# Expert-choice routing on four partitions per row, token lists alone, and gate weights carried in the gathered rows

### Which function is being tuned?

```python
x = x + attention_a(layernorm(x))
x = x + ffn(layernorm(x))
x = x + attention_b(layernorm(x))
x = x + ffn(layernorm(x))

def ffn(x, gate_w, w1, w2):              # 8 experts, hidden size 512
    n, t, d = x.shape                    # 4, 1024, 128
    k = 2 * t // 8                       # 256 tokens for each expert of each sequence
    probs = softmax(einsum('ntd,de->nte', x, gate_w)).transpose(0, 2, 1)
    g, m = top_k(probs, k)               # 32 rows (sequence, expert) of 1024 probabilities
    h = gelu(einsum('nekd,edf->nekf', x[m], w1))
    h = einsum('nekf,efd->nekd', h, w2)
    out = zeros(n * t, d).at[flat(m)].add(g[..., None] * h)
    return out.astype(bfloat16)
```

### What does the change do?

The probabilities (`pairs`) are laid out by quarters, and two transposes on TensorE turn them so that each of the 32 rows lies on 4 partitions of 256 tokens each (`key`). The search keeps its 15 rounds of three tries (four in the first), but a try is now one number per partition: VectorE compares 128x256 elements and adds them up in the same instruction (`accum_out`), and one matmul with `same` adds the four quarters. Ranks come from two running sums (`tensor_tensor_scan`) and the matrix `earlier`; two transposes bring the slots back. Only token numbers are moved into lists, by VectorE alone. The gate weights go into 8 more columns of the normalized rows in DRAM (544 bytes each), written by GpSimd, and come back with the gathered rows, which are kept longer (6 buffers for 4). ScalarE normalizes two of the four sequences. TensorE's loops over rounds and sequences are written out.

```diff
+ROW = P + E
...
+        pairs = sb("pairs", [P, HALVES, QUARTERS, ROWS])
+        key = sb("key", [P, SPAN])
+        tries, found = sb("tries", [P, 1 + TRIES]), sb("found", [P, 2 + TRIES])
+        reached, cnt = sb("reached", [P, 1 + TRIES, SPAN], F16), sb("cnt", [P, 1 + TRIES], F16)
+        above, equal, order, taken, rank = (sb(n, [P, SPAN], F16) for n in ("above", "equal", "order", "taken", "rank"))
+        whole, coarse, fine = sb("whole", [P, T * ROWS]), sb("coarse", [P, T * ROWS], F16), sb("fine", [P, T * ROWS], F16)
+        is_coarse, moved = (sb(n, [P, B, T * E, COARSE], F16) for n in ("is_coarse", "moved"))
+        is_fine = sb("is_fine", [P, B, T * E, FINE], F16)
...
+        psL, psC, psK = (ps(n, [P, 512]) for n in ("psL", "psC", "psK"))
+        lists = psL[:, 0:GROUPS * QUARTERS * COARSE].rearrange("p (g q c) -> p g q c", g=GROUPS, q=QUARTERS)
...
+        def by_tile(ap, b):
+            return ap.rearrange("p h q (b e) -> p b q h e", b=B)[:, b]
...
+                need(sp, s_gates, B)
                 for b in range(B):
-                    sp.wait_ge(s_xs, ONE + (b + 1) * T)
-                    sp.dma_start(xn_tiles[:, b * T:(b + 1) * T, :], xs[b % 2][:]).then_inc(s_xn[b % 2], 16)
-                for i in range(2):
-                    sp.wait_ge(s_xn[i], ONE + 16 * B // 2)
+                    xs_done(sp, b)
+                    sp.dma_start(xn_tiles[:, b * T:(b + 1) * T, :], xs[:, b * T:(b + 1) * T, :]).then_inc(s_xn, 16)
+                need(sp, s_xn, 16 * B)
...
-                def count(mask, k=0):
...
+                need(pe, s_pairs, 1)
+                for h in range(HALVES):
+                    last = pe.transpose(psK[:, h * P:(h + 1) * P], pairs[:, h].rearrange("p q r -> p (q r)"), w["ident"][:])
+                last.then_inc(s_key, 1)
+                counted = 0
+                for n in range(rounds):
+                    k = TRIES + (1 if n == 0 else 0)
+                    counted += k
+                    need(pe, s_cnt, counted)
+                    pe.matmul(psC[:, 0:k], w["same"][:], cnt[:, 0:k], start=True, stop=True).then_inc(s_count, 1)
+                need(pe, s_cnt, counted + 2)
+                pe.matmul(psC[:, 0:1], w["same"][:], cnt[:, 0:1], start=True, stop=False)
+                pe.matmul(psC[:, 0:1], w["earlier"][:], cnt[:, 1:2], start=False, stop=True).then_inc(s_count, 1)
+                need(pe, s_cnt, counted + 3)
+                pe.matmul(psC[:, 8:9], w["earlier"][:], rank[:, SPAN - 1:SPAN], start=True, stop=True).then_inc(s_count, 1)
+                need(pe, s_slot, 1)
+                for h in range(HALVES):
+                    last = pe.transpose(psK[:, h * P:(h + 1) * P], slot[:, h * P:(h + 1) * P], w["ident"][:])
+                last.then_inc(s_back, 1)
+                for b in range(B):
+                    need(pe, s_moved, b + 1)
                     for g in range(E // QUARTERS):
                         for t in range(T):
                             rows = slice(t * E + g * QUARTERS, t * E + (g + 1) * QUARTERS)
-                            group = bass.ds(b * (E // QUARTERS) + g, 1)
-                            last = pe.matmul(lists[:, group].rearrange("p a q k c -> p (a q k c)"),
-                                             is_fine[:, bass.ds(b, 1), rows, :].rearrange("p a r f -> p (a r f)"),
-                                             moved[:, bass.ds(b, 1), rows].rearrange("p a r k c -> p (a r k c)"),
+                            last = pe.matmul(lists[:, b * (E // QUARTERS) + g].rearrange("p q c -> p (q c)"),
+                                             is_fine[:, b, rows, :].rearrange("p r f -> p (r f)"),
+                                             moved[:, b, rows, :].rearrange("p r c -> p (r c)"),
                                              start=(t == 0), stop=(t == T - 1))
                     last.then_inc(s_listed, 1)
...
             @block.gpsimd
             def _(pool):
-                pool.wait_ge(s_pairs, ONE + 1)
...
+                need(pool, s_pairs, 1)
                 for b in range(B):
-                    pool.wait_ge(s_coarse, ONE + b + 1)
-                    for k in range(1, COLS):
-                        move(nc.gpsimd, b, k).then_inc(s_moved, 1)
+                    nc.gpsimd.tensor_scalar(xs[:, b * T:(b + 1) * T, P:ROW].rearrange("p (q h) e -> p q h e", h=HALVES),
+                                            by_tile(pairs[:], b), 1.0 / WS, None, op0=ALU.mult).then_inc(s_gates, 1)
...
+                def norm_x(b):
+                    need(act, s_shift, 1)
+                    for t in range(T):
+                        i = b * T + t
+                        nc.scalar.activation(xs[:, i, 0:P], net.x[:, i, :], ACT.Identity, bias=shift[:, i:i + 1],
+                                             scale=rstd[:, i:i + 1]).then_inc(s_xs[b % 2], 1)
...
+                norm_x(1)
+                xT_high(0)
+                xT_high(1)
+                norm_x(3)
+                xT_high(2)
+                xT_high(3)
...
+                need(dve, s_key, 1)
+                done.step(nc.vector.tensor_copy(key[:], psK[:, 0:SPAN]))
+                settle()
+                steps = w["steps"]
+                reach = found[:, 0:1]
+                def probe(n, scale, add):
+                    k = TRIES + (1 if n == 0 else 0)
+                    at = 0 if n == 0 else 1
+                    first = 0 if n == 0 else 1 + TRIES * n
+                    done.step(nc.vector.tensor_scalar(tries[:, at:at + k], steps[:, first:first + k], scale, add,
+                                                      op0=ALU.mult, op1=ALU.bypass if add is None else ALU.add))
                     settle()
+                    for i in range(k):
+                        nc.vector.tensor_scalar(reached[:, i, :], key[:], tries[:, at + i:at + i + 1], 0.0, op0=ALU.is_ge, op1=ALU.add,
+                                                accum_out=cnt[:, i:i + 1]).then_inc(s_cnt, 1)
+                    need(dve, s_count, n + 1)
+                    done.step(nc.vector.scalar_tensor_tensor(found[:, 1:1 + k], psC[:, 0:k], float(CAP), tries[:, at:at + k],
+                                                             ALU.is_ge, ALU.mult))
                     settle()
+                    done.step(nc.vector.reduce_max(reach, found[:, 0:1 + k], AX_X))
                     settle()
+                probe(0, base[:], None)
+                for n in range(1, SCALES):
...
+                for n in range(SCALES, rounds):
+                    probe(n, unit[:], reach)
+                nc.vector.tensor_scalar(above[:], key[:], reach, 0.0, op0=ALU.is_gt, op1=ALU.add,
+                                        accum_out=cnt[:, 0:1]).then_inc(s_cnt, 1)
+                nc.vector.tensor_scalar(equal[:], key[:], reach, 0.0, op0=ALU.is_equal, op1=ALU.add,
+                                        accum_out=cnt[:, 1:2]).then_inc(s_cnt, 1)
+                need(dve, s_cnt, TRIES * rounds + 3)
+                done.step(nc.vector.tensor_tensor_scan(order[:], equal[:], equal[:], 0.0, ALU.add, ALU.max))
+                need(dve, s_count, rounds + 1)
+                done.step(nc.vector.tensor_scalar(room[:], psC[:, 0:1], -1.0, float(CAP), op0=ALU.mult, op1=ALU.add))
+                settle()
+                done.step(nc.vector.scalar_tensor_tensor(taken[:], order[:], room[:], equal[:], ALU.is_le, ALU.mult))
+                settle()
+                done.step(nc.vector.tensor_tensor(taken[:], taken[:], above[:], ALU.add))
+                settle()
+                nc.vector.tensor_tensor_scan(rank[:], taken[:], taken[:], 0.0, ALU.add, ALU.max).then_inc(s_cnt, 1)
+                need(dve, s_count, rounds + 2)
+                nc.vector.scalar_tensor_tensor(slot[:], rank[:], psC[:, 8:9], taken[:], ALU.add, ALU.mult).then_inc(s_slot, 1)
+                need(dve, s_back, 1)
...
+                done.step(nc.vector.tensor_scalar(whole[:], psK[:, 0:T * ROWS], 1.0 / FINE, -0.5 - 0.5 / FINE, op0=ALU.mult, op1=ALU.add))
                 settle()
                 done.step(nc.vector.tensor_scalar(whole[:], whole[:], ROUND, None, op0=ALU.add))
                 settle()
-                done.step(nc.vector.tensor_scalar(whole[:], whole[:], -ROUND, None, op0=ALU.add))
...
+                done.step(nc.vector.tensor_scalar(coarse[:], whole[:], -ROUND, None, op0=ALU.add))
+                settle()
+                done.step(nc.vector.scalar_tensor_tensor(fine[:], coarse[:], -float(FINE), psK[:, 0:T * ROWS], ALU.mult, ALU.add))
+                settle()
+                def where(out, part, first, b):
                     n = out.shape[3]
                     return nc.vector.tensor_tensor(out[:, b].rearrange("p (t e) n -> p t e n", t=T),
-                                                   w["iota"][:, 0:n][:, None, None, :].to_broadcast([P, T, E, n]),
...
+                                                   w["iota"][:, first:first + n][:, None, None, :].to_broadcast([P, T, E, n]),
```

(162 more changed lines are left out.)

118 lines of the change are left out of this document (29 added, 89 removed).

### What did one profiled run look like?

The page is one execution under the profiler, slowest core; times in us unless marked ns, Lnnn a source line. Parts: engine busy times, 40 slices in busy tenths (PEclk is TensorE's granted clock), DMA queues, the critical chain, the costliest instruction groups (busy, mean ns, idle before and its releaser), DMA issues. The chain is left out here.

```text
span 1378.5 us, 30046 instructions
## 1 busy us (share of the span) xinstructions
PE 1002.9 (73%) x11610; PEld 775.2 (56%) x11610; DVE 1036.5 (75%) x2242; ACT 645.7 (47%) x1233; POOL 849.0 (62%) x436
## 2 busy tenths in 40 slices
PE   3654333399995588897888888988998543279997
PEld 1221222298885256565666656656666433169997
DVE  5697788478885467778877787778878777758886
ACT  2786100143332366676756666666677410034442
POOL 0455014575530699889989989888898010676650
PEclk9998555599998689999999999999999955579999
DMA  8000200011100189999999999999999620011111
GB/s 287 1 0 0 62 0 1 17 36 27 29 21 1 46 153 150 165 161 162 166 151 182 167 175 155 173 153 169 162 166 184 112 59 1 1 39 31 45 45 33
DMA packets 336133, 127.08 MB, mean 92 GB/s; under 512 B 309248, under 2 KB 326656, under 8 KB 335744
## 3 DMA queue, kind: packets, MB, share of 16 engines
q1 hardware_dynamic: 331904, 116.87, 47.1%
q0 software_dynamic: 4096, 8.40, 2.3%
HBM read 18.26 MB, written 6.29 MB: 18 GB/s over the span
## 5 line engine op out<-in xcount | busy, mean ns | idle before, releaser
L1264 PE MATMUL psO<-v_hi,pT_hi 128*128 128x128 f16 x1152 | 206.6, 223 | 66.8 <-DMA pT_lo<-p_lo 65.3
L956 POOL DMA_INDIRECT xg<-xn,idx x128 | 181.7, 1419 | 113.1 <-PE psX L967 65.1
L1279 DVE TENSOR_TENSOR p_lo<-psS,p_hi 128x1024 f16<-128x1024 f32 x144 | 176.1, 1223 | 78.9 <-ACT p_hi L1325 77.2
L1264 PE MATMUL psO<-v_hi,pT_lo 128*128 128x128 f16 x1152 | 206.7, 223 | 0.0
L1264 PE MATMUL psO<-v_lo,pT_hi 128*128 128x128 f16 x1152 | 206.4, 222 | 0.0
L1317 ACT ACTIVATE psS<-psS,nmax 128x1024 f32<-128x1024 f32 (+7 forms) x256 | 184.5, 725 | 9.6 <-DVE nmax L1272 9.5
L1272 DVE TENSOR_REDUCE nmax<-psS 128x1 f32<-128x1024 f32 (+7 forms) x256 | 180.8, 744 | 6.3 <-PE psS L1231 6.3
L1264 PEld LDWEIGHTS psO<-v_hi,pT_hi 128*128 128x128 f16 x1152 | 114.5, 99 | 87.4 <-DMA pT_lo<-p_lo 78.2
L1473 POOL TENSOR_TENSOR turned<-straight,cos 128x1024 f32<-128x1024 f32 x48 | 112.8, 2350 | 68.7 <-ACT straight L1333 68.7
L1325 ACT ACTIVATE p_hi<-psS 128x1024 f16<-128x1024 f32 x144 | 147.0, 1021 | 0.3
L1475 POOL TENSOR_TENSOR swapped<-swapped,sin 128x1024 f32<-128x1024 f32 x48 | 112.7, 2347 | 39.7 <-DMA swapped<-straight 36.4
(11 more groups left out here) (233 smaller groups left out, 3021.2 us busy)
## 6 DMA issues: line engine op xcount, KB each, us to landing
swapped<-straight SPq DMA_DIRECT2D x96, 256.0 KB, 3.8
w_raw<-in_w SPq DMA_DIRECT2D x2, 2048.0 KB, 10.4
xn<-xs SPq DMA_DIRECT2D x8, 512.0 KB, 3.2
pT_hi<-p_hi SPq DMA_TRANSPOSE x144, 3.7
pT_lo<-p_lo SPq DMA_TRANSPOSE x144, 3.4
x<-in_x SPq DMA_DIRECT2D x4, 512.0 KB, 5.6
xg<-xn,idx POOLq DMA_INDIRECT x128, 3.1
out<-x SPq DMA_DIRECT2D x4, 512.0 KB, 3.4
```

The costliest lines, as they stand in the source:

```text
L956: pool.indirect_dma_start(xg[n % XB][:, c, :], None, xn_dram, bass.IndirectOffsetOnAxis(ap=idx[:, c, n:n + 1], axis=0)).then_inc(s_xg[n % ...
L1264: last = pe.matmul(psO[:, z * P:(z + 1) * P], p[:, at + i, :], v[r][:, i, cols], start=(i == 0 and m == 0), stop=(i == q and m == 2))
L1279: nc.vector.tensor_tensor(p_lo[r][:], bank_of(u)[:], p_hi[r][:], ALU.subtract).then_inc(s_lo, 1)
```

### How fast was the old version?

| what | value |
| --- | --- |
| time, median of 3 runs | 1384.54 us (1379.53 to 1384.88) |
| the profiled execution: its time, its span | 1380.3 us, 1378.5 us |
| busy over the span: PE, DVE, ACT, POOL | 1002.9, 1036.5, 645.7, 849.0 us |
| 200 to 250 us (first expert layer, routing): DVE, POOL, PE busy, granted clock | 41.82, 23.86, 17.47 us, 0.50 |
| 1150 to 1200 us (second expert layer, routing) | 39.87, 23.86, 17.95 us, 0.50 |
| 1250 to 1300 us (second expert layer, units) | 41.01, 32.01, 49.56 us, 1.00 |

### What was expected?

The prediction took routing, a chain of small VectorE instructions with waits on TensorE and GpSimd, to bound the gain. Its terms sum to 31 us a layer, 62 in both: 1384.5 less 62 gives 1322 us, range 1309 to 1339.

### What happened to the run time?

Faster: a run takes 3.7% less time than it did.

| kernel | time, median of the runs | profiled execution: time, span | routing, first and second layer |
| --- | --- | --- | --- |
| before | 1383.45 us (1379.53 to 1384.88) | 1380.3 us, 1378.5 us | 105.5 us, 106.3 us |
| after | 1330.15 us (1327.02 to 1338.2) | 1330.69 us, 1328.8 us | 80.6 us, 80.6 us |

The ratio is 0.9628, with a 95% interval of 0.9581 to 0.9675: 3.7% faster. Routing is counted from VectorE's first instruction of the stage to the start of the instruction that writes the token numbers (idx). It lost 25.0 and 25.7 us, 50.6 us in all. The two spans differ by 49.7 us, so the whole gain of the profiled executions lies in routing, and the rest of the kernel took about 1 us more.

The account below looks back on a forecast made before the run.

Parts of the forecast that it names:

- Routing alone: Both expert layers: no unit starts before token numbers are stored, so routing savings, 31 us a layer, come off the end.
- Masks and lists: Routing from about 1170 to 1197.3 us, 27 us: without GpSimd 3.5 us a sequence, 14.5 us in all, 13 saved.
- Ranks: Rank computation in each layer's routing: about 2 us saved.
- normalizing on two engines: Normalizing the rows in each layer's routing, split over two engines: 2 us saved.
- transposes with the copy: Added transposes and the copy of the keys in each layer's routing: cost 1 us.
- the search: Routing from 1120.0 to 1161.7 us, 41.7 us: 2.0 us a round, 30 us in all, 11 to 12 saved.
- The comparisons: Three per search round, 1.09 us before: still 128x256 elements, so they stay near 1.1 us.
- the rest of the round: Search steps between comparisons shrink from 32 or 96 columns to one to four, with one matmul for 24.
- The doubt about adding up: Search comparisons that add up may each take 0.1 to 0.2 us more, 10 to 19 us; called possible.
- the wait for the lists: VectorE's 4.79 us wait at the end of masks and lists, said to hang on GpSimd's share.
- Spreading: Spreading the lists, 1197.3 to 1203.7 us, 6.4 us: half the copies and no sums leave about 2.3, 4 saved.

### Why was the prediction right, and where it missed?

**The main cause.** Taking the weights out of the lists made over half of the gain. With this part alone put into the kernel before, it took 1350.77 us where the kernel before took 1380.09 on the same chip, a ratio of 0.9797 (0.9764 to 0.9831) against 0.9628 for the whole change. In the traces it took 14.3 and 14.9 us off the two layers' routing, of the 25.0 and 25.7 us of the whole change. In the second layer 10.1 us of that are masks and lists beside which GpSimd no longer works, 3.0 us are copies and sums that spreading no longer needs, and 1.6 us are the first rounds of the search, beside which GpSimd had cut the weights in parts.

Between VectorE and GpSimd it was mostly the sharing that cost, less the waiting. Putting twelve unused GpSimd products in each layer back beside the masks, with no one waiting for them, brought the new kernel from 1330.15 to 1350.96 us (ratios 0.9628 and 0.9788). A mask of 128x2048 took 2.28 us alone and 3.14 us beside GpSimd, one of 128x512 0.68 and 1.54 us. The Trainium skill, in "SBUF — State Buffer", section "Who interferes with whom", says that a VectorE instruction with two SBUF inputs contends with a GpSimd instruction that reads SBUF, and that the port pair they share is an exclusive lock. The trace agrees: with both at work GpSimd's equal products lasted from 1.4 to 3.1 us, a product of 3.10 us beside the 3.14 us mask, and each VectorE instruction grew by the same 0.86 us.

**What was foretold and came true.** Routing alone sets what the change is worth, and the units behind it don't mind rows of 544 bytes or six buffers: routing lost 25.0 and 25.7 us, and the profiled spans differ by 49.7 us. Masks and lists were to save 13 us a layer and saved 13.1. Ranks were to save 2 (1.8), normalizing on two engines 2 (1.9), and transposes with the copy to cost 1 (0.7 net, after 0.46 us for a scaling instruction that is gone). The forecast was 1322 us in a range of 1309 to 1339; 1330.15 us lies inside, 8 us above it.

**Where it missed: the search.** The prediction put a round at 2.0 us and the saving at 11 to 12 us a layer. A round took 2.28 us, the search 35.0 us for 41.7, and 6.7 us were saved: about 5 us short in each layer, 10 us in both. With the 2 us by which spreading fell short, that is the difference between the 62 us forecast and the 50 us of the profiled spans (the medians, 1383.45 and 1330.15 us, differ by 53). Even of the 6.7 us, 1.6 came with the weights alone, from the rounds that GpSimd had slowed; the layout on four partitions is worth about 5 us a layer.

Two sizes in this term were off. The comparisons were to stay near 1.1 us; they took about 1.3, since adding up in the same instruction makes them start 0.40 us apart and a reading of the sum of 0.09 us follows. With the adding taken out (the search then finds nothing) they start 0.27 us apart, a round took 1.87 us, the search 28.7 us and the kernel 1319.33 us. And the rest of the round came to 1.0 us, not 0.9: an instruction on one to four numbers still takes 0.16 to 0.29 us and the wait for one matmul is the 0.28 us that the wait for 24 was. A third piece was left out: fifteen rounds of 2.28 us are 34.2 us, and the fourth try of the first round and three small steps on the scale bring them to 35.0. The doubt about adding up was named in the prediction, as 0.1 to 0.2 us a comparison; what it measured is 0.07 us more than a comparison of the kernel before took, and 0.14 us more than a plain comparison of the same kind.

The Trainium skill, in "VectorE: DVE Perf Modes", section "The perf-mode tier table", has tensor_scalar on fp32 in SBUF at two elements a cycle; "SBUF — State Buffer", "Who interferes with whom", excepts the form that writes out its accumulator from the two-port modes. Worked out from the first page's clock of 0.96 GHz (section "Specifications"), 256 elements need 0.27 us at one a cycle and 0.13 at two, an estimate; the difference of 0.13 us agrees with the 0.40 less 0.27 us of the traces.

**Right sum, half of the cause: the wait for the lists.** The prediction gave GpSimd's share the whole 4.79 us that VectorE waited for the lists. In the kernel before, 2.3 us of it were that: TensorE started the last sequence's products 2.3 us after VectorE's part was done. The other 2.47 us were these 16 products themselves, which take 0.61 us with operands written out and not addressed by a loop's count. Putting that loop alone back into the new kernel raised the wait from 0.71 to 2.99 us. The 13 us of masks and lists, put back one after the other in the new kernel, are 9.5 us of sharing, 1.0 of waiting for GpSimd and 2.3 of the loop; with all three the stretch took 27.0 us where it had been 27.5. The sum came true because the sequence was priced from one mask without GpSimd, with half a microsecond over for the wait, whatever the wait's cause; that the loop would go too was luck as far as this term goes, since the prediction doesn't name it.

No run has GpSimd waited for without VectorE beside it. GpSimd's last product in the kernel before took 1.09 us with VectorE idle all the while. Twelve of these are 13 us, an estimate, about what VectorE's own masks take (13.7 us), so without the sharing little would have been left to wait for.

**Spreading** was to save 4 us and saved 3.0: the sixteen copies that stay take 3.4 us, 0.21 us each, and not 2.3. Before, a copy and the scaling beside it started together every 0.3 us, so dropping one of the two did not halve the time.

What stays unresolved: the loop's 2.3 us and the 1.0 us of waiting for GpSimd stand in the traces alone. The time of the kernel with the loop, 1330.79 us, can't be told from the 1330.15 us without it.

### What carries over to other kernels?

Before giving GpSimd a share of elementwise work, look at how long the neighbour's same instruction takes with and without it: here twelve GpSimd products, some 13 us of work by the estimate above, cost VectorE 9.5 us, and removing the work (moving the weights along with rows that are gathered anyway) paid more than reshaping the search. When a chain of small steps is narrowed, price each step at the shortest duration that such an instruction shows in the trace, and price an instruction that also adds up apart from the plain one. A wait for several engines is divided by putting each back alone, and by looking at when each of them was done, not by the name on the row.

### What did the hardware show that was not expected?

- VectorE and GpSimd took turns: beside GpSimd each of VectorE's two-input instructions grew by 0.86 us, be it 0.68 or 2.28 us long, so many short instructions suffer more than a few long ones.
- TensorE's matmuls with operands addressed by a loop's count came every 0.17 us or so (2.67 us for 16), written-out ones every 0.03 us (0.61 us for 16, the last one's length included). Inside a loop but with fixed operands they came about every 0.04 us (1.07 us for 24).
- In the second layer the second unit's 128x256 matmuls took 0.27 us after the change and 0.42 us before; the granted clock was 0.83 at 1165 to 1170 us of the one and 0.50 at 1215 to 1220 us of the other, the two levels being 2.4 and 1.2 GHz. The clock rose one unit sooner, and the units of that layer ended 1.3 us sooner after idx (173.4 for 174.8 us). In the first layer no such gain was seen (180.2 and 179.9 us from idx to the next block's start). Why it rose sooner no run here shows.
